# Expert rows that carry their own weight, and indirect DMAs that add the outputs to sums in memory

### Which function is being tuned?

```python
def _L0_attn_ref(input_data, qk, ov):
    scores = jnp.einsum('bsd,de,bte->bst', input_data, qk, input_data) / SCALE
    scores = jnp.where(causal, scores, -jnp.inf)
    attn = jax.nn.softmax(scores, axis=-1)
    return jnp.einsum('bst,btd,de->bse', attn, input_data, ov)

def _L0_ffn_ref(input_features, centroids, ln_g, ln_b, w1, b1, w2, b2):
    x = input_features.reshape(-1, D)
    eid = jnp.argmax(x @ centroids.T, axis=-1)
    alpha = jax.nn.sigmoid(jnp.sum(x * centroids[eid], axis=-1, keepdims=True))
    ...
    xln = xn * ln_g[eid] + ln_b[eid]
    for e in range(E):
        h = jax.nn.relu(xln @ w1[e] + b1[e])
        ffn = ffn + onehot[:, e:e + 1] * (h @ w2[e] + b2[e])
    out = x + alpha * ffn
    return out.reshape(input_features.shape)

xn = _layernorm(x, axis=-1)
x = x + _L0_attn_ref(xn, ...) + _L0_ffn_ref(xn, ...)
```

### Which lines change?

- The rows kept in memory get a 129th column: the token's weight, with the scale of the second matrix in it. A fetched row brings its weight along, and ACT copies each output tile out of PSUM with that column as its scale, one instruction for a tile instead of one for two.
- SP keeps the residual sums in `sorted_y` before the outputs come: groups 5 to 7 without attention early on, groups 0 to 4 with attention when it is done. The indirect stores add to them (`compute_op=ALU.add`).
- At the end SP copies groups 0 to 4 straight from `sorted_y` to `out`. Groups 5 to 7 are loaded: group 5 is added by one DVE instruction, and groups 6 and 7 enter as the other summand of their attention quotients. The 32 instructions of DVE that weighted and added are gone.
- Each indirect transfer, fetch or store, waits for the landing of the one two before it.
- PE loads all experts' numbers at one place, a new job REG behind BLK.
- ORDER is another list: the fetches run further ahead of the experts (GA.24 before SO.0), the stores reach far into the attention behind the experts (SO.22 at X.44, SO.38 at X.69), and the second variances (R2) come later. The lists themselves are left out below.

```diff
@@ -165,15 +163,18 @@
     LOW_BY_TENSOR = 4
     N_CONST = N_EARLY + 10
     SLOTS = 32
+    LANDED = 16
     SPARE = 14
-    BURST = 4
+    APART = 2
     KF = 5
     Y_FIRST = (7,) if KF == 7 else (6, 7)
+    Y_LAST = tuple(range(KF, NG - len(Y_FIRST)))
     FST = KF // BG * STEPS + STEP0[KF % BG]
 
 
     x_t = x.rearrange("b (t p) d -> p (b t) d", p=P)
     out_t = out.rearrange("b (t p) d -> p (b t) d", p=P)
+    out_rows = out.rearrange("b s d -> (b s) d")
 
     with ExitStack() as ctx:
         def sb(name, shape, dt=F32):
...
@@ -183,7 +184,7 @@
             return ctx.enter_context(nc.semaphore(name))
 
         x_sb = sb("x_sb", [P, NT, P])
-        xn = sb("xn", [P, NT, P])
+        xn = sb("xn", [P, NT, P + 1])
         xs = xn
         yg = xn
         kT_hi = sb("kT_hi", [P, N], F16)
...
@@ -456,7 +459,7 @@
             late = b * BG + g - KF
             return (5, 6) if late >= 0 and late % 2 == 0 else (3, 4)
 
-        token_rows = sorted_x.bitcast(F32)[0:N, :]
+        token_rows = bass.AP(sorted_x.bitcast(F32).tensor, 0, [[P + 1, N], [1, P + 1]])
         token_ys = sorted_y[0:N, :].rearrange("(t p) d -> p t d", p=P)
         w1_bytes, w2_bytes, pick_bytes = (flat(t[:]).bitcast(U8) for t in (w1_hl, w2_hl, pick))
 
@@ -511,6 +514,21 @@
                 wait(sp, s_w2lo, e - RW + 1)
                 sp.dma_start(w2_raw[:, e % RW, :].rearrange("p (c d) -> p c d", d=P),
                              w2[e, :, :].rearrange("(c p) d -> p c d", p=P)).then_inc(s_w2l[e % RW], 16)
+
+            def keep_rows(g):
+
+                sp.wait_ge(s_scaled, g + 1)
+                sp.wait_ge(s_weight, 1)
+                sp.dma_start(token_rows[g * GW:(g + 1) * GW, :].rearrange("(t p) d -> p t d", p=P),
+                             xn[:, g * GT:(g + 1) * GT, :]).then_inc(s_kept, 16)
+
+            def keep_sums(g):
+
+                sp.wait_ge(s_base, g + 1)
+                sp.wait_ge(s_col0, 3)
+                if g < KF:
+                    sp.wait_ge(s_att, 2 * (g + 1))
+                sp.dma_start(token_ys[:, g * GT:(g + 1) * GT, :], x_sb[:, g * GT:(g + 1) * GT, :]).then_inc(s_kept_sums, 16)
 
             for g in range(X_FIRST):
                 load_x(g)
...
@@ -531,19 +549,21 @@
                 if job[0] == "W2l" and job[1] + RW < E:
                     load_w2(job[1] + RW)
                 if job[0] == "S":
-                    g = job[1]
-                    sp.wait_ge(s_scaled, g + 1)
-                    sp.dma_start(token_rows[g * GW:(g + 1) * GW, :].rearrange("(t p) d -> p t d", p=P),
-                                 xn[:, g * GT:(g + 1) * GT, :]).then_inc(s_kept, 16)
+                    keep_rows(job[1])
+                if job == ("COL0",):
+                    for g in range(KF, NG):
+                        keep_sums(g)
+                if job[0] == "QT" and job[3] == 1 and job[1] * BG + job[2] < KF:
+                    keep_sums(job[1] * BG + job[2])
 
             for u in range(SPARE):
                 sp.wait_ge(s_yst[u], 16 * len(range(u, NS, SPARE)))
-            for g in range(NG):
-                sp.dma_start(yg[:, g * GT:(g + 1) * GT, :], token_ys[:, g * GT:(g + 1) * GT, :]).then_inc(s_yin[g], 16)
-            for g in range(NG):
-                if g in Y_FIRST:
-                    continue
-                sp.wait_ge(s_sum, g + 1)
+            for g in range(KF, NG):
+                sp.dma_start(yg[:, g * GT:(g + 1) * GT, 0:P], token_ys[:, g * GT:(g + 1) * GT, :]).then_inc(s_yin[g], 16)
+            for g in range(KF):
+                sp.dma_start(out_rows[g * GW:(g + 1) * GW, :], sorted_y[g * GW:(g + 1) * GW, :]).then_inc(s_out, 16)
+            for i, g in enumerate(Y_LAST):
+                sp.wait_ge(s_sum, i + 1)
                 sp.dma_start(out_t[:, g * GT:(g + 1) * GT, :], x_sb[:, g * GT:(g + 1) * GT, :]).then_inc(s_out, 16)
             for g in Y_FIRST:
                 for f in range(2):
...
@@ -628,28 +648,36 @@
                 pool.tensor_tensor(out=xn[:, on, 1:P], in0=xn[:, on, 1:P],
                                    in1=r2[:, on].unsqueeze(2).broadcast_to([P, GT, P - 1]), op=ALU.mult).then_inc(s_scaled, 1)
 
+            transfers = []
+
+            def transfer_before():
+
+                if len(transfers) >= APART:
+                    pool.wait_ge(*transfers[-APART])
+
             def fetch_rows(t):
                 if t == 0:
                     pool.wait_ge(s_fetch, 1)
                     pool.wait_ge(s_kept, 16 * NG)
                 if t >= SLOTS:
                     pool.wait_ge(s_yst[(t - SLOTS) % SPARE], 16 * ((t - SLOTS) // SPARE + 1))
-                if t and t % BURST == 0:
-                    pair = (t - 1) // FT
-                    pool.wait_ge(s_xs[pair % (SLOTS // FT)], 16 * FT * (pair // (SLOTS // FT) + 1))
+                transfer_before()
                 pool.indirect_dma_start(out=xs[:, t % SLOTS, :], out_offset=None, in_=token_rows,
                                         in_offset=bass.IndirectOffsetOnAxis(
-                                            ap=fetch[:, t:t + 1], axis=0)).then_inc(s_xs[t % SLOTS // FT], 16)
+                                            ap=fetch[:, t:t + 1], axis=0)).then_inc(s_xs[t % LANDED], 16)
+                transfers.append((s_xs[t % LANDED], 16 * (t // LANDED + 1)))
 
             def store_rows(t):
                 pool.wait_ge(s_ysb, t // FT + 1)
                 if t == 0:
                     pool.wait_ge(s_store, 1)
+                    pool.wait_ge(s_kept_sums, 16 * NG)
                 wait(pool, s_yst[t % SPARE], 16 * (t // SPARE))
-                if t and t % BURST == 0:
-                    pool.wait_ge(s_yst[(t - 1) % SPARE], 16 * ((t - 1) // SPARE + 1))
+                transfer_before()
                 pool.indirect_dma_start(out=sorted_y[:, :], out_offset=bass.IndirectOffsetOnAxis(
-                    ap=store[:, t:t + 1], axis=0), in_=xs[:, t % SLOTS, :], in_offset=None).then_inc(s_yst[t % SPARE], 16)
+                    ap=store[:, t:t + 1], axis=0), in_=xs[:, t % SLOTS, 0:P], in_offset=None,
+                                        compute_op=ALU.add).then_inc(s_yst[t % SPARE], 16)
+                transfers.append((s_yst[t % SPARE], 16 * (t // SPARE + 1)))
 
             newton_steps = [0]
 
@@ -858,6 +886,9 @@
                 v.tensor_scalar(eneg[:], eneg[:], 1.0, None, ALU.add).then_inc(s_alpha, 1)
                 v.wait_ge(s_alpha, 1)
                 v.reciprocal(alpha[:], eneg[:]).then_inc(s_alpha, 1)
+                v.wait_ge(s_alpha, 2)
+                v.tensor_scalar(column(xn[:, :, P:P + 1]), alpha[:], 1.0 / (W_SCALE * W_SCALE), None,
+                                ALU.mult).then_inc(s_weight, 1)
 
             def reduce_unit(job):
                 _, b, g, i, c = job
...
@@ -891,29 +922,29 @@
                 if b == 0:
                     v.wait_ge(s_col0, 3)
                 v.wait_ge(s_base, k + 1)
-                if k in Y_FIRST:
-                    v.wait_ge(s_sum, k + 1)
+                if f == 0 and k in Y_FIRST:
+                    v.wait_ge(s_yin[k], 16)
+                if f == 0 and k in Y_LAST:
+                    v.wait_ge(s_kept_sums, 16 * NG)
                 pair = bank[sums(b, g)[f]][:, 0:2 * (P + 1)].rearrange("p (t d) -> p t d", t=2)
                 v.reciprocal(inv_den[:, 2 * f:2 * f + 2], pair[:, :, P]).then_inc(s_quot, 1)
                 v.wait_ge(s_quot, nth[job] + 1)
                 for i in range(2):
-                    dst = x_sb[:, k * GT + 2 * f + i, :]
-                    ins = v.scalar_tensor_tensor(out=dst, in0=pair[:, i, 0:P], scalar=inv_den[:, 2 * f + i:2 * f + i + 1],
-                                                 in1=dst, op0=ALU.mult, op1=ALU.add)
+                    t = k * GT + 2 * f + i
+                    share, dst = inv_den[:, 2 * f + i:2 * f + i + 1], x_sb[:, t, :]
+                    if k in Y_LAST:
+                        ins = v.tensor_scalar(dst, pair[:, i, 0:P], share, None, ALU.mult)
+                    else:
+                        rest = yg[:, t, 0:P] if k in Y_FIRST else dst
+                        ins = v.scalar_tensor_tensor(out=dst, in0=pair[:, i, 0:P], scalar=share, in1=rest,
+                                                     op0=ALU.mult, op1=ALU.add)
                 ins.then_inc(s_att, 1)
 
-            def weigh(i):
-                g = i // GT
-                if i % GT == 0:
-                    v.wait_ge(s_yin[g], 16)
-                    v.wait_ge(s_att, 2 * min(g + 1, NG - len(Y_FIRST)))
-                    v.wait_ge(s_base, g + 1)
-                if i == 0:
-                    v.wait_ge(s_alpha, 2)
-                ins = v.scalar_tensor_tensor(out=x_sb[:, i, :], in0=yg[:, i, :], scalar=alpha[:, i:i + 1],
-                                             in1=x_sb[:, i, :], op0=ALU.mult, op1=ALU.add)
-                if i % GT == GT - 1:
-                    ins.then_inc(s_sum, 1)
+            def add_rest(g):
+                on = slice(g * GT, (g + 1) * GT)
```

(83 more changed lines are left out.)

25 lines of the change are left out of this document (22 added, 3 removed).

### Where does the old version spend its time?

One profiled execution on the slowest core, in us unless ns is written; L12 is line 12 of the kernel. 1 busy time (PEld: TensorE's weight loads), 2 busy tenths in 40 slices (PEclk: granted clock), 3 DMA queues, 4 the chain that ended last, 5 costly groups with the idle time before them and its releaser, 6 DMA issues.

```text
span 237.3 us, 6953 instructions
## 1 busy us (share of the span) xinstructions
PE 221.6 (93%) x2542; PEld 173.4 (73%) x2542; DVE 184.8 (78%) x486; ACT 149.9 (63%) x327; POOL 120.2 (51%) x164
## 2 busy tenths in 40 slices
...
GB/s 185 299 212 92 132 78 120 69 3 257 15 0 0 0 41 32 35 47 33 47 25 42 49 54 51 57 47 56 51 45 58 41 41 32 73 293 150 133 26 67
...
## 3 DMA queue, kind: packets, MB, share of 16 engines
...
## 4 chain that ended last, share of the span: by engine, by line
PE 72%; DVE 14%; issue 5%; ACT 5%; DMA 1%; SPq 1%; DVEq 0%; ACTq 0%
PE psum L1295 6%; PE psum L1296 6%; PE psum L1297 6%; PE psum L1269 5%; PE psum L1339 4%; PE psum L1347 4%; PE psum L1330 4%; PE psum L1340 4%; PE psum L1447 4%; PE psum L1472 4%; PE psum L1471 4%; PE psum L1473 4%; DVE row_max L869 4%; PE psum L1449 3%; PE psum L1448 3%
## 5 line engine op out<-in xcount | busy, mean ns | idle before, releaser
L640 POOL DMA_INDIRECT xn<-sorted_x,fetch x39 | 39.0, 1001 | 44.1 <-DVE fetch L843 24.6
L1036 ACT ACTIVATE p_sb<-psum 128x512 f32<-128x512 f32 (+1 forms) x80 | 42.4, 537 | 20.6 <-PE psum L1330 13.7
L869 DVE TENSOR_REDUCE row_max<-psum 128x1 f32<-128x512 f32 (+3 forms) x80 | 45.6, 602 | 11.0 <-PE psum L1269 8.2
L651 POOL DMA_INDIRECT sorted_y<-xn,store x39 | 38.9, 997 | 22.9 <-issue 9.5
L884 DVE TENSOR_TENSOR p_lo<-p_sb,p_hi 128x512 f16<-128x512 f32 (+3 forms) x56 | 34.1, 618 | 18.1 <-ACT p_sb L1036 17.7
L1030 ACT ACTIVATE p_hi<-psum 128x512 f16<-128x512 f32 (+3 forms) x56 | 30.3, 546 | 14.7 <-PE psum L1347 8.2
L1156 ACT ACTIVATE h_hi<-psum 128x512 f16<-128x512 f32 x39 | 23.3, 597 | 21.7 <-PE psum L1449 20.8
L1004 DVE SCALAR_TENSOR_TENSOR h_lo<-psum,h_hi 128x512 f16<-128x512 f32 x39 | 26.4, 685 | 9.0 <-ACT h_hi L1156 9.0
L1447 PE MATMUL psum<-x2T,w_hl 128*128 128x128 f16 x156 | 27.8, 219 | 2.5 <-issue 2.0
L1295 PE MATMUL psum<-qT_hi,kT_hi 128*128 128x512 f16 (+1 forms) x80 | 28.3, 354 | 0.1
L1296 PE MATMUL psum<-qT_lo,kT_hi 128*128 128x512 f16 (+1 forms) x80 | 28.3, 353 | 0.0
...
## 6 DMA issues: line engine op xcount, KB each, us to landing
...
xn<-sorted_x,fetch POOLq DMA_INDIRECT x39, 2.6
sorted_y<-xn,store POOLq DMA_INDIRECT x39, 2.3
...
```

Of the source, the lines that this page charges most:

```text
L640: pool.indirect_dma_start(out=xs[:, t % SLOTS, :], out_offset=None, in_=token_rows, in_offset=bass.IndirectOffsetOnAxis(ap=fetch[:, t:t + ...
L651: pool.indirect_dma_start(out=sorted_y[:, :], out_offset=bass.IndirectOffsetOnAxis(ap=store[:, t:t + 1], axis=0), in_=xs[:, t % SLOTS, :], ...
L869: v.tensor_reduce(row_max[:, i, c:c + 1], bank[bank_of[unit]][:, 0:w], AX.X, ALU.max).then_inc(s_max, 1)
L1036: a.activation(p_sb[:, u, off:GW], bank[SCORE[n % R]][:, off:GW], ACT.Exp, scale=SCALE).then_inc(s_exp, 1)
```

### How long did it take before?

| | |
|---|---|
| time, median of 3 runs | 237.88 us (236.61 to 239.54) |
| time of the profiled execution | 239.1 us |
| span of its trace | 237.3 us |
| PE busy | 221.6 us (93%) |
| DVE busy | 184.8 us (78%) |
| ACT busy | 149.9 us (63%) |
| POOL busy | 120.2 us (51%) |
| the chain that ended last | PE 72%, DVE 14%, issue 5%, ACT 5%, DMA 1% |
| indirect fetches, 39 | issue to landing 2.6 us (median) |
| indirect stores, 39 | issue to landing 2.3 us (median) |

### Did it help?

New time over old: 1.0945, so slower.

| | before | after |
|---|---|---|
| time, median of 10 runs each | 236.97 us | 260.94 us (257.40 to 264.48) |
| after by before, ratio of the means | | 1.0945, 95% interval 1.089 to 1.100 |
| span of the trace | 237.3 us | 259.9 us |
| PE busy | 221.6 us | 223.7 us |
| DVE busy | 184.8 us | 176.8 us |

The traced run of the kernel after (261.67 us) and three of its ten runs fell in a slower state of the chip; the ratio leaves such runs out, as do the times given from here on, by which the kernel after takes 260.18 us (median of seven).

A forecast was written before the change was run, and what follows sets the result against it. PE was taken to bound the kernel where the change acts. A less loaded DVE at the end (0.5 to 1 us) and the register loads (1 us) gave about 2 us less, 238 - 2 = 236; range 231.5 to 243.0 us.

The forecast's parts named there:

- Two transfers in 3.0 us, so the last store begins near 205: POOL's indirect transfers: 1.5 us each, 53 behind the first store at 125.0 take 80 us, so the last begins as before.
- the likeliest case: Whole kernel: time within 2% of before, chance 0.57, with the last store beginning near 205 us.
- If an add landed 1 us later, the last store would begin near 224: POOL's adding stores: 2 us each instead of 1.5, sums of groups 5 to 7 wanted on DVE at about 222.
- the strongest way to a slower end: Adds landing over 1 us late hold DVE and the last attention until about 230; about 245 us; slower by over 2%: 0.25.
- PE bounds, so the weighings taken from DVE free nothing: Stretches loading, weighting and storing outputs: PE busy 10.00 of 10 us, so taking 32 weighings from DVE frees an unawaited engine.
- The 0.5 to 1 us forecast for the end: Behind 225 us, PE has 8.74 of 12 us; a less loaded DVE shortens the end by 0.5 to 1 us.
- The register loads give back about 1 us: PE's three register loads become two at one earlier place; of 2.0 us lost, about half, 1 us, comes back.

### Why was the prediction wrong?

**The main cause.** An indirect store that adds is dearer than a plain one, in two ways: it holds POOL for 1.55 us instead of 0.97, and it lands 3.3 us after its issue instead of 2.3. Since each transfer also waited for the landing of the one two before it, a pair of stores took 4.07 us and a fetch among them 2.0 us, the last of 39 stores began at 240.7 us instead of 202.6, and the sums of group 5 came into the chip's memory at 247 us. DVE works in order, so its addition of group 5 held it for 16.2 us, and PE for 16.1. With plain stores in the same kernel, which leaves the kept sums out of the result, the time was 240.84 us instead of 260.18; with the adds kept and the spacing at four it was 241.94. With nothing but the adds, and the zeros that they add to, put into the kernel before, spaced in its old bursts, it was 260.80 against 237.04. So the adds are the cause, and a spacing of four in the changed kernel takes most of their cost away.

**"Two transfers in 3.0 us, so the last store begins near 205": the step that failed.** The forecast took the 3.0 us from two plain stores of the kernel before and priced the adding stores like them. With plain stores in the new kernel a pair did take 3.01 us; with adds it took 4.07. Of the 36 us by which the last store missed 205, the adds made 22.7: with plain stores it began at 217.9. The other 13 did not hold DVE: with plain stores it had no wait for the loaded sums. The trace of before has no add in it, so no row of it could price one, and the likeliest case should not have been put on the price of a plain store.

**"If an add landed 1 us later, the last store would begin near 224": right mechanism, undersized.** The landing was 1.0 us later. But the first store began at 130.38 us (forecast 125, the first fetch having come 5.3 us late), the 14 fetches among the stores took 28.15 us (forecast 21, since a fetch waits for a slow store as well), and the 38 steps from store to store 82.15 us (forecast 78, for 39 of them): 130.38 + 28.15 + 82.15 = 240.68. The 6 us for landing and loading were right (240.7 to 247.0), and DVE stood ready for the sums at 230.8 us, where 222 was forecast. The case had been named as the strongest way to a slower end, at 245 us, and was given a quarter of the chance.

**"PE bounds, so the weighings taken from DVE free nothing": borne out as far as it was tried.** No run took out the weighings alone. DVE's busy time fell by 8 us and no kernel tried was faster than before; with the spacing at four and the register loads put back, PE was busy 30.00 of 30 us from 190 to 220 us, as before, with 4.4 us less of DVE. The 0.5 to 1 us forecast for the end was not seen in any run.

**"The register loads give back about 1 us": wrong in sign.** Loaded at one place, the 39 numbers stopped PE for 5.7 us where 2.0 had been lost before, with the loads at three places. The place also lies in front of the matrices whose result starts the first fetch, which began at 87.5 instead of 82.2 us. Put back, with all else of the change kept, they brought some 6 us (254.23 against 260.18); with the spacing at four as well, some 2 us (239.89 against 241.94).

**What stays open.** With both waits out, adding stores and new order kept, the kernel takes 239.89 us, 1.1% over before. No single wait shows it, and the traced run of that kernel spans no more than that of the kernel before (236.9 us against 237.3).
